# Reordering the gated rows' transposes, the output projection and one silu in a one-core Mamba-2 and mixture-of-experts kernel

**Profile.** One profiled execution on the slowest core, in us unless ns is written; L12 is line 12 of the kernel. 1 busy time (PEld: TensorE's weight loads), 2 busy tenths in 40 slices (PEclk: granted clock), 3 DMA queues, 4 the chain that ended last, 5 costly groups with the idle time before them and its releaser, 6 DMA issues.

```text
span 922.0 us, 14573 instructions
## 1 busy us (share of the span) xinstructions
PE 860.7 (93%) x4920; PEld 677.9 (74%) x4921; DVE 629.4 (68%) x1365; ACT 413.9 (45%) x833; POOL 557.5 (60%) x699
## 2 busy tenths in 40 slices
PE   3899999999999999999999999799789999999993
PEld 2668778778878878878877877678667777777782
DVE  4997877876876886886886886988713333233686
ACT  2753653653653553553553552561123333333355
POOL 2288298288288298298298278302457777776243
PEclk9999999999999999999999999999999999999997
DMA  7000100100100100100000032250433223232784
GB/s 265 1 1 1 47 1 1 47 1 1 47 1 1 47 1 2 46 1 1 1 1 1 1 114 72 91 133 23 171 103 103 102 102 103 102 102 92 236 264 162
DMA packets 40713, 59.73 MB, mean 65 GB/s; under 512 B 4631, under 2 KB 31095, under 8 KB 40399
## 3 DMA queue, kind: packets, MB, share of 16 engines
q1 hardware_dynamic: 31003, 36.18, 12.2%
q0 software_dynamic: 6816, 18.62, 6.1%
q10 hardware_dynamic: 2836, 4.18, 1.3%
HBM read 36.55 MB, written 22.41 MB: 64 GB/s over the span
## 4 chain that ended last, share of the span: by engine, by line
PE 49%; POOL 17%; DVE 15%; issue 5%; ACT 5%; DMA 1%; SPq 0%; POOLq 0%; DVEq 0%; ACTq 0%
PE W L785 9%; PE W L496 4%; PE W L498 4%; PE W L497 4%; POOL yg L1727 3%; POOL dx L1723 3%; PE O L825 3%; PE Y L825 3%; PE X L489 3%; DVE g_lo L1090 2%; ACT ygn L1494 2%; PE I L758 2%; POOL xdt L1686 2%; POOL S L1713 2%; POOL dx L1716 2%
## 5 line engine op out<-in xcount | busy, mean ns | idle before, releaser
L785 PE MATMUL W<-w_s,he_sh 128*128 x284 | 96.0, 460 | 1.7 <-ACT he_sh L1564 1.7
L1068 DVE TENSOR_TENSOR_SCAN mid<-X,ident 128x512 f32<-128x512 f32 x64 | 77.7, 1221 | 19.5 <-PE X L614 19.1
L1770 POOL DMA_INDIRECT routed_y<-ob,sidx x71 | 70.1, 987 | 29.8 <-issue 18.0
L1494 ACT ACTIVATE ygn<-yg 128x512 f32<-128x512 f32 x32 | 20.2, 631 | 148.8 <-POOL yg L1727 148.8
L1756 POOL DMA_INDIRECT xl<-normed_x,gidx x71 | 69.8, 983 | 25.0 <-issue 19.8
L1295 DVE TENSOR_TENSOR he_sh<-he_sh,W 128x176 f32<-128x176 f32 x71 | 24.0, 338 | 86.6 <-ACT he_sh L1555 78.3
L496 PE MATMUL W<-split_h,split_w 128*128 128x512 f32 x176 | 80.6, 458 | 0.0
L1555 ACT ACTIVATE he_sh<-W 128x176 f32<-128x176 f32 x71 | 22.5, 317 | 112.4 <-PE W L785 112.4
L498 PE MATMUL W<-split_h,split_w 128*128 128x512 f32 x176 | 69.4, 394 | 0.0
L785 PEld LDWEIGHTS W<-w_s,he_sh 128*128 128x128 f32 x284 | 53.6, 190 | 21.2 <-issue 2.4
L497 PE MATMUL W<-split_h,split_w 128*128 128x512 f32 x176 | 69.0, 392 | 0.0
(11 more groups left out here) (319 smaller groups left out, 2684.5 us busy)
## 6 DMA issues: line engine op xcount, KB each, us to landing
yl<-routed_y SPq DMA_DIRECT2D x32, 256.0 KB, 3.8
xa<-x SPq DMA_DIRECT2D x8, 512.0 KB, 4.0
w_s<-w SPq DMA_DIRECT2D x1, 2816.0 KB, 10.7
mixed_x<-xa SPq DMA_DIRECT2D x5, 512.0 KB, 2.9
xa_rest<-mixed_x SPq DMA_DIRECT2D x5, 512.0 KB, 6.2
out<-xa_rest SPq DMA_DIRECT2D x20, 128.0 KB, 3.2
normed_x<-v SPq DMA_DIRECT2D x4, 512.0 KB, 3.3
normed_x<-hs_sh SPq DMA_DIRECT2D x4, 512.0 KB, 2.9
```

Source lines behind the costliest of these rows:

```text
L785: mm = pe.matmul(bk[:, 0:w], xT[:, k, :], w12_s[:, k, cols], start=(k == 0), stop=(k == KD - 1))
L1068: dve.tensor_tensor_scan(L[:, h, :], X[(h + 1) % 2][:, :], ident4[:, :, :].rearrange("p c t -> p (c t)"), 0.0, ALU.mult, ALU.add).then_inc ...
L1770: pool.indirect_dma_start(yr_dram, column(sidx, n), ob[:, n % 4, :], None).then_inc(s_sc[n % 4], 16)
```

**Old kernel.**

| what | value |
|---|---|
| time, median of 3 runs | 925.42 us (925.12 to 927.03) |
| the profiled execution: its time, and its span | 923.89 us, 922.0 us |
| TensorE matmul busy | 860.7 us (93%) |
| VectorE busy | 629.4 us (68%) |
| GpSimd busy | 557.5 us (60%) |
| ScalarE busy | 413.9 us (45%) |
| chain of work that ended last | TensorE 49%, GpSimd 17%, VectorE 15%, ScalarE 5% |

**Computes.**

```python
# attention layer of one Mamba-2 block, x: (2, 2048, 256)
residual = hidden_states                       # = layernorm(x)
hs = _layernorm(hidden_states, ln_w, ln_b)
zxbcdt = hs @ W_in                             # z, xb, B, C, dt
dt = softplus(dt + dt_bias); dA = exp(dt * -exp(A_log))
def step(state, inp):                          # scan over 2048 positions, 8 heads of 64
    dBx = (dt_t[:, :, None] * x_t)[..., None] * B_t[:, :, None, :]
    state = state * dA_t[:, :, None, None] + dBx
    y_t = einsum('bhpn,bhn->bhp', state, C_t)
yg = (ys + D * xh) * silu(z)
yn = yg * rsqrt(mean(yg * yg, -1) + EPS) * norm_w
attn = yn @ W_out                              # 512 -> 256, the "projection"
mlp = gelu(hs @ fc1_w + fc1_b) @ fc2_w + fc2_b # 256 -> 1024 -> 256, fc2 is the "second layer"
x = x + _layernorm(attn + mlp + residual)
# then: 8 routed experts, top 2 of them for each token, and a shared one:
sh = silu(xf @ sw1.T) * (xf @ sw2.T) @ sw3.T
x = x + _layernorm(routed + sh)
```

**Change tried.** In every chunk TensorE's order becomes: `Y`, the scores of the next chunk, `yT` of the chunk before, the second layer, `out_proj` of the chunk before. In the last chunk `yT` stood ahead of `Y`, and `out_proj` ahead of the second layer; both now stand behind. The transposes of the next block's input in the last chunk (`x_to_v`) stand in front of and in the middle of the second layer. VectorE's `low_y` moves behind the masks (in the last chunk behind `t2`), and its `take_xbd(i + 1, 0)` ahead of `finish_b(i, 2)`. GpSimd's program is not touched. In the last stage ScalarE's `silu_sh(7, 1)` stands ahead of `norm_four(4)`, and VectorE's `gate_sh(7, 1)` and `gate_sh(7, 2)` ahead of `last_adds(4)`.

```diff
--- before.py
+++ after.py
@@ -635,8 +635,6 @@
                                        xbd[:, c, XB + g * HD:XB + (g + 1) * HD],
                                        xw[:, c % 2, g * JH * HD:(g + 1) * JH * HD], start=True, stop=True)
                     mm.then_inc(inc_done, 1)
-                    if c == CH - 1:
-                        yT(i, c - 1)
                     pe.wait_ge(m_ready, i * 8 + 2 * c + 2)
                     if c > 0:
                         pe.wait_ge(t2_done, i * 4 + c)
@@ -647,19 +645,15 @@
                         mm = pe.matmul(Y[:, lo * HD:(lo + n) * HD], M[:, c % 2, h, :],
                                        xdt[:, c % 2, lo * HD:(lo + n) * HD], start=True, stop=True)
                     mm.then_inc(y_done, 1)
+                    if c < CH - 1:
+                        scores(i, c + 1, 0)
+                        scores(i, c + 1, 1)
+                    if c > 0:
+                        yT(i, c - 1)
                     if c == CH - 1 and i < NB - 1:
                         pe.wait_ge(v_ready, i * 4 + 8)
                         pe.wait_ge(s_ready, i * 8 + 8)
                         x_to_v(0, X[1])
-                        out_proj(i, c - 1)
-                        x_to_v(1, X[0])
-                    elif c == CH - 1:
-                        out_proj(i, c - 1)
-                    else:
-                        if c > 0:
-                            yT(i, c - 1)
-                        scores(i, c + 1, 0)
-                        scores(i, c + 1, 1)
                     if i == 0 and c == 0:
                         pe.wait_ge(w2_hi, 2)
                         pe.wait_ge(w2_lo, KF)
@@ -671,10 +665,14 @@
                         pe.wait_ge(o_used, i * 4 + c - 1)
                     for k in range(KF):
                         t = slice(c * P, (c + 1) * P)
+                        if c == CH - 1 and i < NB - 1 and k == KF // 2:
+                            pe.wait_ge(ynt_ready, i * 4 + c)
+                            pe.wait_ge(ynl_ready, i * 4 + c)
+                            x_to_v(1, X[0])
                         pe.matmul(OB[c % 2][:, 0:DM], g_hi[:, k, t], fc2_r[:, 0, k, :], start=(k == 0), stop=False)
                         pe.matmul(OB[c % 2][:, 0:DM], g_hi[:, k, t], fc2_r[:, 1, k, :], start=False, stop=False)
                         pe.matmul(OB[c % 2][:, 0:DM], g_lo[:, k, t], fc2_r[:, 0, k, :], start=False, stop=False)
-                    if 0 < c < CH - 1:
+                    if c > 0:
                         out_proj(i, c - 1)
 
                 if i < NB - 1:
@@ -1106,18 +1104,16 @@
                         dve.tensor_tensor(S[q, :, g * HD:(g + 1) * HD], S[q, :, g * HD:(g + 1) * HD],
                                           X[1][q, 0:JH * HD].rearrange("p (j d) -> p j d", j=JH),
                                           ALU.add).then_inc(s_ready, 1)
-                    if c == CH - 1:
-                        low_y(i, c - 1)
                     dve.wait_ge(y_done, i * 4 + c + 1)
                     dve.wait_ge(t1_done, i * 4 + c + 1)
                     if c > 0:
                         dve.wait_ge(yg_ready, i * 4 + c)
                     dve.tensor_tensor(t2[:], t1[:], Y[:, :], ALU.add).then_inc(t2_done, 1)
-                    if 0 < c < CH - 1:
-                        low_y(i, c - 1)
                     if c < CH - 1:
                         mask(c + 1, 0)
                         mask(c + 1, 1)
+                    if c > 0:
+                        low_y(i, c - 1)
                     if i == 0 and c == 0:
                         for k in range(DI // P):
                             dve.wait_ge(w2_hi, 3 + k)
@@ -1134,9 +1130,10 @@
                     dve.tensor_tensor(wsh[:, 1], w12_sh[:], wsh[:, 0].bitcast(F32), ALU.subtract).then_inc(wsh_lo, 1)
                     normed(1)
                     low(0)
+                if i < NB - 1:
+                    take_xbd(i + 1, 0)
                 finish_b(i, CH - 2)
                 if i < NB - 1:
-                    take_xbd(i + 1, 0)
                     take_xbd(i + 1, 1)
                     dve.wait_ge(hst_ready, i * 2 + 4)
                     split_made(hsT[:], hs_made, i + WEIGHT_SPLITS + 1)
@@ -1377,9 +1374,9 @@
             last_adds(3)
             mix(10)
             mix(11)
-            last_adds(4)
             gate_sh(7, 1)
             gate_sh(7, 2)
+            last_adds(4)
             mix(12)
             mix(13)
             last_adds(5)
@@ -1619,9 +1616,9 @@
             silu_sh(7, 0)
             norm_four(3)
             squares(18, 19, 20, 21)
+            silu_sh(7, 1)
             norm_four(4)
             squares(22, 23)
-            silu_sh(7, 1)
             squares(24, 25)
             norm_four(5)
             squares(26, 27, 28, 29)
```

**Estimate beforehand.** It took TensorE as nearly always busy in the chunk loop, with a GpSimd and ScalarE loop almost as long. 925.4 + 6.5 (seven turns) - 1 (last stage) = 931 us, range 923 to 935 us.

**Effect.** Slower: a run takes 1.5% more time than it did.

The change made the kernel slower: 939.9 us (939.7 to 940.14, 4 runs) against 925.27 us before (924.09 to 927.03, 4 runs), a ratio of 1.0154 with a 95% interval of 1.0140 to 1.0168. The span of the profiled execution rose from 922.0 to 937.9 us.

What follows compares the result with a forecast made beforehand.

Steps and rivals of the forecast that it cites:

- the way that was forecast: Last chunk: projection of chunk 2 behind the second layer delays statistics, GpSimd's roots and chunk 3's transposes; 6.5 us over seven turns.
- the path and its delay: Last chunk: statistics begin at about 302.2 instead of 301.1, chunk 3's transposes at about 305.9 instead of 304.85.
- What comes free: Last chunk: Y matmuls fill TensorE's 1.06 us idle time before the transposes, so about 1 us a block comes free.
- the cost of a turn: From block to block: projection of chunk 3 and next block's products about 0.9 us later a block, 6.5 us over seven turns.
- my steps: Last chunk: work before the statistics ends near 302.1 instead of 303.1; chunk 3's transposes begin about 305.9 instead of 304.85.
- The step that failed: At the turns: TensorE idles about 2 us before chunk 3's transposes; what follows moves about 0.9 us later a block.
- the silu made early: Last stage: the last down product, 5.5 us long, could start up to 3 us earlier; counted as 1 us gained.
- the rhythm: Last stage: scalings come every 6 to 7 us, set by ScalarE and GpSimd, limiting the counted gain to 1 us.
- The side that I had put against it: Statistics have more slack, idle 1.06 and 0.44 us gained in seven blocks, tail yields 3 us: near 912 us; faster 0.17.

Runs made afterwards that it cites:

- both kernels with filler matmuls: The changed kernel with extra matmuls of constants in TensorE's idle time ahead of chunk 3's transposes each turn: four took 943.83 us, two 934.75 us.

**Why the prediction was right in its direction and wrong in its size.**

I had forecast 931 us, in a range of 923 to 935; 939.9 us were measured. The kernel got slower by the way that was forecast, and by 14.6 us instead of 5.6. About half of the loss, 7.8 us, is TensorE's work at a lower clock, for which the forecast had nothing.

**The main cause, as measured.** In the last chunk of each block the change puts the projection of chunk 2 behind the second layer. VectorE's statistics of chunk 2 need it, GpSimd's inverse root needs the statistics, and GpSimd makes the root that scales chunk 3's rows only behind that one. TensorE then idles 2.06 us ahead of chunk 3's transposes at each turn (the passage from one block to the next), and in three of seven turns its clock falls to half afterwards (granted clock 0.50). With the projection put back ahead of the second layer, and one input transpose with it, the kernel took 928.5 us. With the projection left behind, but GpSimd's two roots swapped, it took 926.2 us. With only the projection moved in the kernel before, it took 948.7 us. With two useless matmuls in the idle time, and the late root as it is, it took 934.75 us.

**Right: the path and its delay.** I had read that the transposes of chunk 3 were late already (0.23 us), so that any delay of the statistics would show, by way of GpSimd's order. I forecast about 2 us of idle time a turn; the trace has 2.06, and swapping GpSimd's two roots took it away.

**Right: what comes free.** I counted about 1 us a block from the idle time that the change closes in chunk 3. At the first turn the next block's first input projection came 1.9 us earlier, and from the third input projection of one turn to the first of the next turn it took 64.9 us instead of 65.8. But part of it came from chunk 1, whose transposes had waited 0.44 us and waited no more; in chunk 3 itself the gain shrank, as TensorE now waited 0.66 us for the state's update ahead of the input transposes, where I had put 0.1 to 0.2 us.

**Mis-sized: the cost of a turn.** I forecast 0.9 us a turn net, 6.5 us in seven. Where the clock did not fall, the time from one turn to the next rose from 69.8 to 71.1 us, 1.3 us: from the first input projection of the next block to the third it took 6.2 us instead of 4.0, 2.25 us more, where my steps had about 2.05 (transposes 1.05 us later, the projection 1.0 earlier), and the gain in the rest of the block was 0.9 us, where they had 1.0. My own steps already gave 1.05 us a turn, and I had written 0.9. With the 1.9 us gained ahead of the first turn, the seven blocks up to the last turn cost 8.2 us by this, not 6.5.

**The step that failed: TensorE's work behind the idle time was priced at full clock.** TensorE "idles for about 2 us", and what follows "moves with it: about 0.9 us later a block". What followed also ran slower: behind three of the seven idle times the granted clock was 0.50, TensorE had 6 instructions in 3 us instead of 14, and each time 1.7 us were lost. That is 5.1 us with no term in my sum. Two matmuls of together 1.9 us in the idle time took the three falls away and brought 4.9 us back from the first turn to the last while nothing got ready sooner, which shows that the idle time caused the falls.

**Without a term, and the clock again: the last block and the start of the experts.** In block 7 the wait ahead of chunk 3's transposes grew from 2.92 to 4.87 us, but up to these transposes only 0.2 us were lost, as the block had gained elsewhere. Behind them, up to the routing, 1.3 us were lost: 37.5 us at a granted clock of 0.96, where the kernel before took 36.2 at 1.00. The kernel with the projection put back waited 2.74 us there, its clock did not fall, and it took 36.2 us as well. From the ranks to the first scatter it took 63.2 us instead of 61.8. The 1.4 us are those of the down product of shared block 3, 8.3 us instead of 6.9 for the same work behind the same idle time of 2.66 us, at a granted clock of 0.61 instead of 0.79. This is not the moved projection's doing as such: the kernel with the swapped roots and the one with the projection put back took 63.2 us there too, with 8.3 us for the down product, and both kernels with filler matmuls 61.7 to 61.8, with 6.9 us. The low clock lasted longer in the one group than in the other; why was not tried and stays open.

**Mis-sized: the last stage.** I counted 1 us for the silu made early; 0.3 us came (65.86 to 65.56 us), which is no more than the spread: the other kernels with the same last stage took 65.6 to 66.1 us. The 5.5 us that I had read for the last down product were its price at half clock; made early, behind a shorter idle time, it took 2.87 us at full clock, and that did not shorten the end either. The last down product was gone from the chain that ended last, but ScalarE's and GpSimd's rounds of 6 to 7 us stood beside it, and the end is theirs. Naming the rhythm was right, expecting anything from the reordering beside it wasn't.

**The side that I had put against it** (more slack in the statistics, some 912 us) did not come: there was no slack in the path by way of GpSimd, as the 0.23 us had said. And no more than about 2 us ahead of the first turn was ever gained by the better order of TensorE: the kernel with the swapped roots, which has all gains and no late root, took 926.2 us and not less than before.

The sum by stretches: -1.9 (up to the first turn) + 10.2 (turns, without the clock) + 5.1 (clock at three turns) + 1.4 (last block, 1.3 of it at a lower clock) + 1.4 (start of the experts, at a lower clock) - 0.3 (last stage) = 15.9 us, the difference of the spans. The clock's part is 5.1 + 1.3 + 1.4 = 7.8 us.

**What to carry to other kernels.**

Before a matmul group moves back, follow its result through every engine's program order, not only through the data: here the rows' root did not depend on the statistics at all, it only stood behind them on GpSimd. An idle time that moves from one place to another and doubles is not a zero sum, since the gaps of 2 us at the turns also put the clock at risk where gaps of 1 us had not. And where two chains stand beside each other at the end, shortening one of them is worth only what the other leaves.

**What the runs showed of the hardware that I had not expected.**

- Equal idle times did not have equal effects. Each of the seven turns of the changed kernel has its 2 us of idle time; the clock fell behind three of them (at 96, 240 and 455 us) and stayed at full level behind the other four. In the kernel before, with idle times of 1.06 us and less from the first turn to the last, and in the kernel with the gap cut to 0.36 us, it fell at no turn. The length alone does not decide: in block 7 of the kernel before it stayed at 1.00 through an idle time of 2.92 us.
- Equal idle times ahead of equal work also had unequal prices. At the end of the 2.66 us ahead of the down product of shared block 3 the clock fell in both kernels, and the product took 6.9 us in the kernel before and 8.3 us in the changed one.
- At the turns the clock fell when TensorE was busy again: 1.00 from 95 to 96 us, where the idle time ended (95.75 us), 0.89 in the next and 0.50 from 97 to 100 us, with TensorE busy. The falls at the turns were thus paid in the work behind the gap.
- A float32 matmul of 128 x 512, as written, stands in the trace as two rows, which begin about 0.43 us apart: four of them took 3.6 us and two 1.88.
